# Expert tiles of grouped batches, with identity matmuls between the tiles, in a fused attention and mixture-of-experts layer

**Trace summary.** How to read it: one execution, slowest core, us unless ns; L and a number is a source line. 1 busy time by engine, 2 the same in 40 slices (tenths; PEclk the granted TensorE clock), 3 DMA queues, 4 the chain that set the end, 5 groups by cost and what they waited for, 6 DMA issues and landing times. The chain is left out here.

```text
span 591.7 us, 11311 instructions
## 1 busy us (share of the span) xinstructions
PE 519.3 (88%) x3300; PEld 316.6 (54%) x3300; DVE 340.9 (58%) x1158; ACT 307.1 (52%) x794; POOL 348.5 (59%) x326
## 2 busy tenths in 40 slices
PE   4689888888999899989999899989998998875970
PEld 3235543555566556655676466655665566543640
DVE  2734547654875487656876487559754964261212
ACT  2210360158546854775456755684568545644760
POOL 2203752783277757775577757775877676453615
PEclk9676886899999999998999999999999999987995
DMA  8900000120013121402032123112321113024131
GB/s 254 242 19 0 1 18 2 50 56 18 24 47 104 28 68 33 117 19 71 25 86 56 27 66 97 46 37 59 96 53 37 41 47 103 23 63 140 35 85 54
DMA packets 47657, 36.21 MB, mean 61 GB/s; under 512 B 3312, under 2 KB 44400, under 8 KB 47344
## 3 DMA queue, kind: packets, MB, share of 16 engines
q1 hardware_dynamic: 43504, 27.06, 16.5%
q0 software_dynamic: 4096, 8.43, 4.9%
HBM read 20.30 MB, written 15.18 MB: 60 GB/s over the span
## 5 line engine op out<-in xcount | busy, mean ns | idle before, releaser
L1431 POOL TENSOR_TENSOR head_rstd<-head_var,minus_half 128x16 f32<-128x16 f32 x32 | 93.3, 2914 | 108.0 <-DVE head_var L1052 101.5
L530 PE MATMUL bank<-w_sb,xT 128*128 x240 | 127.0, 612 | 0.0
L1211 DVE TENSOR_TENSOR act_sb<-silu_h,bank 128x256 f32<-128x256 f32 x120 | 50.1, 418 | 104.5 <-ACT silu_h L809 97.3
L1037 DVE TENSOR_TENSOR probs<-bank,tab 128x512 f32<-128x512 f32 x128 | 82.4, 685 | 41.4 <-PE bank L414 30.6
L802 ACT ACTIVATE xT<-bank,mod_ffn 128x128 f32<-128x128 f32 x120 | 54.8, 457 | 91.4 <-PE bank L519 91.3
L414 PE MATMUL bank<-q_heads,kT 32*128 32x512 f32 x256 | 84.0, 692 | 3.9 <-DVE probs L1037 3.8
L1467 POOL DMA_INDIRECT y_back<-results,dest_back x64 | 61.6, 963 | 40.7 <-issue 28.0
L555 PE MATMUL bank<-w_sb,actT 128*128 x480 | 79.6, 289 | 1.3 <-ACT y_rows L822 1.3
L1447 POOL DMA_INDIRECT rows<-n_rows,dest x64 | 62.5, 976 | 27.1 <-issue 17.1
L809 ACT ACTIVATE silu_h<-bank 128x256 f32<-128x256 f32 x120 | 46.0, 383 | 45.3 <-PE bank L530 45.3
L547 PEld LDWEIGHTS bank<-tab,act_sb 128*128 128x128 f32 x240 | 29.4, 143 | 72.1 <-issue 58.8
(11 more groups left out here) (155 smaller groups left out, 860.1 us busy)
## 6 DMA issues: line engine op xcount, KB each, us to landing
tile_rows<-rows SPq DMA_DIRECT2D x24, 322.5 KB, 3.7
results<-y_rows SPq DMA_DIRECT2D x24, 320.0 KB, 3.2
x_sb<-in_x SPq DMA_DIRECT2D x8, 256.0 KB, 3.0
w_sb<-in_w SPq DMA_DIRECT2D x1, 2048.0 KB, 19.0
out<-out_sb SPq DMA_DIRECT2D x7, 256.0 KB, 3.2
w_sb<-in_w SPq DMA_DIRECT2D x1, 1024.0 KB, 14.6
rows<-n_rows,dest POOLq DMA_INDIRECT x64, 2.3
y_back<-results,dest_back POOLq DMA_INDIRECT x64, 2.5
```

Of the source, the lines that this page charges most:

```text
L530: pe.matmul(h_bank[k % 2][:], xT[:, k % 2, :], w13_sb[:, bass.ds(tile_experts[k % 4], 1), :].rearrange("p o c -> p (o c)"), start=True, st ...
L1037: dve.tensor_tensor(probs[:, g * HG:(g + 1) * HG, :], bank(f"score{t}{g}")[:].rearrange("p (h m) -> p h m", h=HG), causal.unsqueeze(1).to_ ...
L1211: dve.tensor_tensor(act_sb[:, k % 2, :], silu_h[:, k % 2, :], h_bank[k % 2][:, I:2 * I], ALU.mult).then_inc(act_ready, 1)
L1431: pool.tensor_tensor(head_rstd[:], head_var[:, t % 2], minus_half[:], ALU.pow).then_inc(pool_norm_step, 1)
```

**Old kernel.**

| | us |
|---|---|
| median of 3 runs | 592.6 |
| lowest, highest | 591.0, 596.84 |
| the profiled execution, by its own time | 593.5 |
| its span in the trace | 591.7 |
| PE busy | 519.3 (88%) |
| GpSimd (POOL) busy | 348.5 (59%) |
| VectorE (DVE) busy | 340.9 (58%) |
| ScalarE (ACT) busy | 307.1 (52%) |

**Computes.**

```python
# B=8 batches of SEQ=512 rows, D=128; 16 heads; E=8 experts, I=256, top 2
h = _layernorm(x) * (1 + ca) + sa
x = x + ga * retention(h)                 # q, k, v, g projections, causal, group norm, o
h = _layernorm(x) * (1 + cb) + sb
logits = h @ gate_w.T
mult, sel = _sparse_mixer_top2(logits, 0.01)
dense_w = zeros((T, E)).at[rows, sel].set(mult)
act = _silu(einsum('th,eih->eti', h, w1)) * einsum('th,eih->eti', h, w3)
y = einsum('eti,ehi->eth', act, w2)
x = x + gb * einsum('eth,te->th', y, dense_w)
```

**Modification.** The tiles of batches 0, 1 and 2, 3 and 4, 5 and 6, and 7 are made in groups: the rows of both batches of a pair are sorted together, so the rounding up to whole tiles is done once for the pair. The bounds are 15, 23, 23, 23 and 15 tiles, 99 in all, where it was 8 times 15. The tiles of all groups run as one pipeline, with a pause of three steps after the first group only. A table gives the steps in each attention stage (0, 0, 8, 10, 4, 12, 14, 9), and the other 48 stand behind the last attention. Tile rows and results sit in a ring of three chunks of five tiles. The rows are scattered after the scale and shift of the second norm, for which four transposes a batch bring them back from the transposed form. The last sums of a batch move from GpSimd to VectorE, and the copies that carried values from stage to stage go. Where a place holds no tile step, `keep_busy` issues identity matmuls into a free bank of `h_bank`, ahead of TensorE's wait. Rows and results have a DRAM buffer for each group. The diff, cut to its core:

```diff
-NT = (TOP * SEQ + E * (P - 1)) // P
-CH = 3
-NTC = NT // CH
+GROUPS = ((0,), (1, 2), (3, 4), (5, 6), (7,))
+GROUP_OF = {b: n for n, members in enumerate(GROUPS) for b in members}
+GT = T * max(len(members) for members in GROUPS)
+GROUP_TILES = [(TOP * SEQ * len(members) + E * (P - 1)) // P for members in GROUPS]
+FIRST_TILE = [sum(GROUP_TILES[:n]) for n in range(len(GROUPS))]
+NT = sum(GROUP_TILES)
+CHUNK_TILES, RING, ROWS_RING = 5, 3, 5
+CHUNKS = []
+for _n, _tiles in enumerate(GROUP_TILES):
+    _count = -(-_tiles // CHUNK_TILES)
+    _ends = [FIRST_TILE[_n] + _tiles * (_c + 1) // _count for _c in range(_count)]
+    CHUNKS += [(_n, _a, _b) for _a, _b in zip([FIRST_TILE[_n]] + _ends, _ends)]
+CHUNK_OF = {k: c for c, (_n, _a, _b) in enumerate(CHUNKS) for k in range(_a, _b)}
+FIRST_CHUNK = [next(c for c, (m, _a, _b) in enumerate(CHUNKS) if m == n) for n in range(len(GROUPS))]
+CLEAR_PARTS = 3
...
+PLACES = 18
+
+
+def spread(steps, first=0, end=PLACES):
+
+    places = end - first
+    here = [0] * first + [steps * (n + 1) // places - steps * n // places for n in range(places)]
+    return here + [0] * (PLACES - end)
+
+
+STEPS_IN = [spread(0), spread(0), spread(8, 1), spread(10), spread(4, 11), spread(12), spread(7, 0, 10)[:10] + spread(7, 10)[10:],
+            spread(9)]
+
+
...
+ENTRY = [k + (3 if k >= FIRST_TILE[1] else 0) for k in range(NT)]
+STEPS = ENTRY[-1] + 4
+COMBINED_AT = {2: 14, 3: 20, 4: 32, 5: 41}
+TILE_OF = {entry: k for k, entry in enumerate(ENTRY)}
+TAIL_STEP = sum(sum(row) for row in STEPS_IN)
...
+            def load_tiles(c):
+
+                n, a, b = CHUNKS[c]
+                sp.wait_ge(*sent(n))
+                if c >= RING:
+                    sp.wait_ge(y_ready, CHUNKS[c - RING][2])
+                at = place_of(a)
+                rows_v, first = rows[n].rearrange("(k p) d -> p k d", p=P), FIRST_TILE[n]
+                sp.dma_start(tile_rows[:, at:at + b - a, :], rows_v[:, a - first:b - first, :]).then_inc(tiles_loaded[c % RING], 16)
+
...
+            def transpose_back(b):
+
+                pe.wait_ge(h2T_ready, b + 1)
+                ps = take(b, "rows2")
+                for t in range(T):
+                    last = pe.transpose(ps[:, t * P:(t + 1) * P], h2T[:, t * P:(t + 1) * P], ident)
+                filled(last)
+
...
+            def tile_step(step):
+
+                if step in TILE_OF:
+                    k = TILE_OF[step]
+                    c = CHUNK_OF[k]
+                    if k == CHUNKS[c][1]:
+                        pe.wait_ge(tiles_loaded[c % RING], (c // RING + 1) * 16)
+                    if k in FIRST_TILE:
+                        pe.wait_ge(dest_ready, FIRST_TILE.index(k) + 1)
+                    for ready, value in tileT_free:
+                        pe.wait_ge(ready, value)
+                    pe.transpose(tileT_bank[:, 0:P], tile_rows[:, place_of(k), 0:D], ident).then_inc(xT_full, 1)
+                    tileT_free[:] = [(xT_ready, k + 1)]
+                    if step - 1 not in TILE_OF:
                         load_expert(k)
...
+            def keep_busy(i, place, times):
+
+                if steps_at(i, place):
+                    return
+                k = next_h[0]
+                if k >= 2:
+                    pe.wait_ge(act_ready, k - 1)
+                for _ in range(times):
+                    pe.matmul(h_bank[k % 2][:, 0:P], ident, ident, start=True, stop=True)
+
+            def attention_and_tiles(i, b):
+                tile_steps(i, 0)
                 if b is not None:
                     transpose_out(b, T - 1)
                 transpose_normed(i)
-                if f is not None:
-                    tile_step(f, 1)
+                keep_busy(i, 1, 2)
+                tile_steps(i, 1)
                 if b is not None:
                     transpose_gated(b, T - 2)
                 project(i, "q")
-                if f is not None:
-                    tile_step(f, 2)
...
                 project(i, "krot")
                 if b is not None:
                     out_project(b, T - 2)
+                    keep_busy(i, 3, 2)
                     transpose_gated(b, T - 1)
-                if f is not None:
-                    tile_step(f, 4)
-                if b is not None:
+                tile_steps(i, 4)
+                if b is not None:
+                    keep_busy(i, 4, 1)
                     out_project(b, T - 1)
-                if f is not None:
-                    tile_step(f, 5)
+                tile_steps(i, 5)
+                keep_busy(i, 5, 2 if i else 9)
                 transpose_k(i)
                 gate_products(i)
+                if i == 0:
+                    keep_busy(i, 5, 13)
                 values_and_gates(i, 0)
                 values_and_gates(i, 1)
                 values_and_gates(i, 2)
-                if f is not None:
-                    tile_step(f, 6)
+                tile_steps(i, 6)
                 if b is not None:
                     tail_transposes(b)
                 values_and_gates(i, 3)
                 if b is not None:
                     logits(b)
                 scores(i, 0, range(TURNS))
-                if f is not None:
-                    tile_step(f, 7)
+                tile_steps(i, 7)
+                keep_busy(i, 7, 3)
                 scores(i, 0, range(TURNS, NG))
-                if f is not None:
-                    tile_step(f, 8)
+                keep_busy(i, 8, 2)
+                tile_steps(i, 8)
                 values(i, 0, b)
                 scores(i, 1, range(TURNS))
-                if f is not None:
-                    tile_step(f, 9)
+                tile_steps(i, 9)
+                keep_busy(i, 9, 3)
                 transpose_out(i, 0)
-                if b is not None:
-                    rank(b, i)
+                if b is not None and GROUPS[GROUP_OF[b]][-1] == b:
+                    rank(GROUP_OF[b], i)
                 scores(i, 1, range(TURNS, NG))
...
+                keep_busy(i, 10, 2)
                 state_update(i, 0)
-                if f is not None:
-                    tile_step(f, 10)
+                if b is not None:
+                    transpose_back(b)
+                tile_steps(i, 10)
                 scores(i, 2, range(TURNS))
+                keep_busy(i, 11, 2)
                 values(i, 1, b)
...
+            def copy_rows(b):
+
+                if b >= ROWS_RING:
+                    act.wait_ge(*sent(GROUP_OF[b - ROWS_RING]))
+                act.wait_ge(turn_full, filled_at(b, "rows2"))
+                ps = bank(b, "rows2")[:].rearrange("p (t d) -> p t d", t=T)
+                act.copy(h2_rows[:, b % ROWS_RING, 0, :, 0:D], ps).then_inc(h2_copied, 1)
+                act.copy(h2_rows[:, b % ROWS_RING, 1, :, 0:D], ps).then_inc(read, 1)
+
...
+            attention(0, None)
+            attention(1, 0, after_tile0=((scatter, 0, 0, 8),))
+            attention(2, 1)
+            attention(3, 2, after_tile0=((scatter, 1, 0, 6),))
+            attention(4, 3, after_gates=((scatter, 1, 6, 16),), after_tile0=((gather, 0, 0, 8),))
+            attention(5, 4, after_tile0=((scatter, 2, 0, 6),))
+            attention(6, 5, after_gates=((scatter, 2, 6, 16),))
+            attention(7, 6, after_gates=((gather, 1, 0, 8),), after_tile0=((scatter, 3, 0, 8),), after_tile2=((scatter, 3, 8, 12),))
+            gate_tile(B - 1, T - 1)
+            scatter(3, 12, 16)
+            power(B - 1, norm[1], ln2_step, rstd2_step, rstd2_ready)
+            for g in (2, 3):
+                gather(g, 0, TOP * T)
+            scatter(LAST, 0, TOP * T)
+            for g in range(4, B - 1):
+                gather(g, 0, TOP * T)
             gather_ready(B - 1)
```

More of the change, by code:

```diff
@@ L82, with steps_at @@
         """.split()
-LATE = [f"raw{T - 1}"] + [f"{name}{t}" for t in (T - 2, T - 1) for name in ("gatedT", "oproj")]
-USE = {name: k for k, name in enumerate(USES)}
-assert len(USES) % TURNS == 0
+LATE = [f"raw{T - 1}", "rows2"] + [f"{name}{t}" for t in (T - 2, T - 1) for name in ("gatedT", "oproj")]
+FILLS = [(i - (name in LATE), name) for i in range(B + 1) for name in PASS if 0 <= i - (name in LATE) < B]
+FILL = {use: k for k, use in enumerate(FILLS)}
 def reader_of(name):
[L90 to L117, removed]
+    return "act" if name.rstrip("0123456789") in ("raw", "gatedT", "hT", "vg", "kT", "rows") else "dve"
+PLACES = 18
[5 more added lines that the diff above has]
+            spread(9)]
+def steps_at(i, place):
+    first = sum(sum(row) for row in STEPS_IN[:i]) + sum(STEPS_IN[i][:place])
+    return range(first, first + STEPS_IN[i][place])
+ENTRY = [k + (3 if k >= FIRST_TILE[1] else 0) for k in range(NT)]
[3 more added lines that the diff above has]
+TAIL_STEP = sum(sum(row) for row in STEPS_IN)
 def program(nc, x, tables, small, vgb, ob, w13, w2, rows, results, out):
@@ L187, in program @@
-        picks, before, picked = sb("picks", [P, T, E]), sb("before", [P, T, E]), sb("picked", [P, E])
+        sum12 = sb("sum12", [P, TOP, GT])
```

(193 more changed lines are left out.)

888 lines of the change are left out of this document (369 added, 519 removed).

**After the run.** New time over old: 0.9667, so faster.

The changed kernel takes 573.97 us (median of five executions, 568.68 to 574.64) where the kernel before takes 592.6 (median of five); the measured ratio is 0.9667, 95% interval 0.9625 to 0.971. It is 18.6 us faster; 50 us were forecast. The profiled execution, 568.68 us with a span of 566.4, is the fastest of the five: its mean granted clock is 0.978, the other four have 0.969 or 0.970, so sums over the trace show 25.3 us of gain.

A forecast was written before the change was run, and what follows sets the result against it. The prediction took TensorE to bound the kernel. From 592.6 us it took 46 for fewer tiles, 8 for the break and 5 for the clock, and added 5 for transposes and 4 for identity matmuls: 543 us, range 525 to 561.

The forecast's parts named there:

- That TensorE bounds a stage, and a tile in it is worth 2.3 us: In attention stages with tiles, TensorE is busy 60.6 of 63 us, and each of 15 tiles costs 2.3 us.
- the 34: In an attention stage, TensorE's 60.6 us less 26.4 for the attention's own work leaves 34.2 us for 15 tiles.
- That the middle between two prices would cover it (-46): Over stages and tail, 21 fewer tiles save 34 us at the tail's price or 57 at the stages'; middle taken, -46.
- 82 us were reckoned: In the attention stages, 36 of 90 tiles leave at 2.3 us each, 82 us.
- That the clock in stages 0 and 1 gives 5 us: In stages 0 and 1, some 100 us at clock 0.73 to 0.81, identity matmuls can raise the clock: -5 us.
- That the break ahead of the last batch's tiles goes (-8): Ahead of the last batch's tiles, 4.9 us idle and a slow refill go, as rows are scattered earlier: -8 us.
- That the transposes cost 5 us, and the identity matmuls 4: On TensorE, four transposes a batch add 5 us; about 140 identity matmuls, 47 us mostly in waiting time, add 4.
- That the scatters and gathers on GpSimd, or the identity matmuls on the path, could eat the gain (598): In stages, GpSimd waits add 12 us and identity matmuls 43 more: 598 us; slower by over 1% had chance 0.03.
- That the chain behind the last tile stays: After the last tile, the last product, store, eight gathers, sums and output stay; no change in time was counted.

**Why the prediction missed.**

The main cause of the measured gain is the clock of TensorE in the first two stages, which the identity matmuls hold up, and not the 21 tiles that were saved. With all else of the change but no identity matmul the kernel took 593.8 us, the time of the kernel before (593.29 in those runs). With identity matmuls in stages 0 and 1 alone beside the regrouping it took 574.25 us, as with all of them (573.97). And the kernel before with nothing but these matmuls took 582.45 us (a ratio of 0.982). The regrouping brings 8.2 us where the matmuls hold the clock (582.45 to 574.25), and none where they don't.

- **That TensorE bounds a stage, and a tile in it is worth 2.3 us.** This is the step that failed. The price came from a window of 39 us (63 to 102) taken for a stage without tiles; the stage runs from 69.78 to 124.26, 54.5 us at a clock of 0.81, and 51.1 us at a clock of 1.00 in the changed kernel. With 15 tiles it takes 61.4. So 15 tiles lengthen a stage by 10 us, not by 34. Two errors lie in the 34. The short window left out over a quarter of the attention's own TensorE work: by the same subtraction with the whole stage (45.20 us at 0.81 are 36.6) a tile has (59.87 - 36.6) / 15 = 1.55 us of TensorE, an estimate near the 1.63 us of the tail, and not 2.3. And even that is not what a tile is worth, as much of it stands in waits that the attention has anyway. Taking 36 tiles from stages 2 to 7 gave 30.1 us, 0.84 us each, where 82 us were reckoned. With half of the identity matmuls the first stage still took 51.65 us at the same clock, so that half does not make this floor.
- **That the middle between two prices would cover it (-46).** The tiles that move to the tail cost their full price there: 15 more at 1.63 us are 24.5 us, against 30.1 gained in the stages. The net is -5.6 us. TensorE 97% busy in the stages meant that it had work ready, and not that less work anywhere in them would end them sooner. Where a tile stands decides. In the kernel before, cut to the first 9 tiles a batch (the rows of the other six left out) and with identity matmuls in their places, stages 2 to 7 stayed at 60.8 to 61.9 us, while stage 1 of that kernel, without tiles, took 53.9. The nine tiles stand ahead of GpSimd's scatters and lengthen the stage by 7.9 us; the last six add nothing. The timeline shows what stands there: GpSimd issues eight scatters, 1.26 us apart, ahead of a gating step that ends in a 3.2 us wait of TensorE. From the first scatter to the end of the stage it is 20.6 us without tiles and 21.0 us with 15. That GpSimd holds this part is read from the timeline; no run moved the scatters, and in which measure the same chain sets each stage of the changed kernel was not tried; its stages with 12 and 14 tiles stand at 59.7 and 61.5 us, where TensorE is busy for all but 1.7 to 2.5.
- **That the clock in stages 0 and 1 gives 5 us.** The direction was right, the size was not: it is 13.1 us between the two traces (114.3 to 101.3) and 10.4 us with the matmuls as the only edit. I had taken the stages for shorter than they are (some 100 us instead of 114), and no price from work at either clock. The change without the matmuls had stage 1 at a clock of 0.74 and 58.1 us. The Trainium skill, "TensorE: Matmul & The Clock Gate", Part 1: The HAM clock gate, gives the array's clock as 1.2 GHz when TensorE has been idle and 2.4 GHz when it is busy. The trace agrees: of eleven stretches of 5 us in stage 1 of the kernel before, two stand at 0.50 and three at 1.00, and its share of 0.81 becomes 0.97 when the same stage's gaps are filled, that of stage 0 goes from 0.74 to 1.00.
- **That the break ahead of the last batch's tiles goes (-8).** In part. There is none ahead of the last batch's tiles now, but a wait of 2.5 us for the rows of batches 5 and 6 stands in the new tail (469.26), with a slow refill after it at about half clock (w1/w3 product 1.71 us instead of 1.02). Before it was 4.9 us of wait.
- **That the transposes cost 5 us, and the identity matmuls 4.** Four transposes take 0.60 us a batch, close to the 0.66 charged. The identity matmuls are 156, 50.7 us of TensorE, and cost nothing that the medians show: outside stages 0 and 1 they leave the time as it is (573.97 against 574.25).
- **That the scatters and gathers on GpSimd, or the identity matmuls on the path, could eat the gain (598).** The matmuls did not. GpSimd did in part: TensorE waits for the gated result 7.1 us in the whole changed trace, where it was 2.7, and in the stage with four tiles GpSimd works without a longer break from 235.50, ten scatters, eight gathers and the gating, to the stage's end at 272.97.
- **That the chain behind the last tile stays.** From the last result to the end it is 22.4 us instead of 18.0. The gathers and sums keep their pace; 6.3 us pass from the last store's issue (560.13) to the end of the span, where 1.9 us passed before. No work shows in them. The regrouped kernel without the later matmuls has it too (6.2 us), and the kernel before with the first ones has not (2.0 us), so it comes with the regrouped program; what it is stays open.

Why the regrouping alone gives 0 and with the matmuls 8 us is shown in part. Without them stages 0 and 1 take 116.2 us, 2 more than in the kernel before, the stage with only 4 tiles falls to a clock of 0.77 (58.7 us instead of 52.6), and the tail takes 5.2 us more: the same 461 instructions of TensorE there are busy for 90.5 us instead of 86.6, and it stands at a clock of 0.50 for one stretch of 10 us. No identity matmul stands in either tail, so why only this one falls so low is open.

**What to carry to other kernels.**

Before pricing work that leaves a stage, measure that stage without it from its own first instruction to the next stage's: the difference in length, divided by the pieces, is what a piece is worth there (0.84 us here), and its busy time (1.6 us here) is not. Look also at which side of the stage's other chains the pieces stand: nine tiles ahead of the scatters made the stage 7.9 us longer, six more at the stage's end nothing. Work that moves from a stage with waits into a packed tail pays its full price. Where a stretch shows a granted clock under 1 and TensorE waits in it, matmuls on operands at hand, into a free bank, ahead of the waits are the first thing to try: here they gave 10.8 us with no other edit.

**What the runs showed of the hardware.**

Inside a stage the granted clock goes between full and half. Two stretches of 5 us in stage 1 of the kernel before:

```profile
69.78:74.78 5.00, 4.51 (x16) 2.19 (x15) 3.24 (x7) 1.45 (x3) 3.69 (x3) 1.00 0.00 0
...
89.78:94.78 5.00, 4.15 (x37) 2.10 (x39) 3.28 (x17) 0.37 (x1) 0.00 (x0) 0.50 0.01 3
```

It fell after waits of a few microseconds and came back late. Windows in the tail of the change without identity matmuls:

```profile
480.90:490.90 10.00, 5.79 (x32) 3.93 (x31) 3.22 (x15) 5.60 (x17) 7.13 (x9) 0.92 0.47 135
490.90:500.90 10.00, 9.13 (x32) 6.54 (x31) 1.55 (x9) 3.23 (x8) 4.72 (x5) 0.50 0.26 64
```

TensorE idled 4.2 of 10 us in the first, 3.6 of them in one wait for tile rows; in the next it was busy for 9.1 of 10 us and yet stood at 0.50, half speed or 1.2 GHz, with 32 instructions done where two windows later there are 56. And the same kernel's executions differ by their clock: the full change took 568.68 us at a mean of 0.978 and 573.8 to 574.6 at 0.97.
